# A four-layer graph network on one core: integer indices in the edge records, scatter goals made in two steps, and later stores in the factor pass

## The chip, the cores and the metric

The kernel runs on one core of one Trainium2 chip. The metric is the device time of one launch in microseconds (us), the median of three runs. The engines are named as in the profile: PE (TensorE) with its weight loads PEld, DVE (VectorE), ACT (ScalarE), POOL (GpSimd) and SP (SyncE, which issues DMAs here).

## What is computed

There are 50000 nodes with 128 features, and 25000 edges with a source `src`, a target `dst` (edges come sorted by dst), 128 features and a weight. Four layers follow each other, each on `h = max(layernorm(x), 0)` and each added to x:

```
# layer 0: graph attention, 8 heads of 16
logits = leaky_relu(a_src[src] + a_dst[dst], 0.2)      # a loop edge for every node as well
alpha  = softmax of logits over the edges of one dst
out    = layernorm(segment_sum(h[src] * alpha, dst) @ proj + b)
# layer 1: message passing
e   = mish(nodes[src] + edge_attr @ W_e + b);  agg = segment_sum(e, dst)
out = relu(concat((1+eps)*nodes + agg, g) @ W1 + b1) @ W2 + b2
# layer 2: factor messages
msg = relu(concat(x[src], edge_attr[...]) @ Wm + bm);  agg = segment_sum(msg, src)
out = x + relu(concat(x, agg) @ Wc + bc)
# layer 3: graph convolution
msg = edge_weight * (h @ weight)[dst];  agg = segment_sum(msg, src)
out = layernorm(elu(agg + b))
```

Every layer gathers node rows by an index per edge, sums messages over edges with the same key, and writes one row per key.

## The kernel before, in words

**Stages.** The program is a row of stages, with a barrier between any two: count_keys (H), attention_inputs (A), attention_edges (F0), attention_outputs (B), message_edges (F1), mlp (C), factor_edges (G) and graph_edges (J). The letter is the prefix of the tile names in the profile. H, A, B and C go over nodes; A and C also write the two edge tables in device memory, t_by_dst (edges ordered by dst) and t_by_src (ordered by src). An edge's row there holds a record of 4 numbers, then its 128 features. The record's numbers are all floats before: dst, src, a pointer into a table of first edges (t_ptr) and the weight.

**Edge stages.** F0, F1, G and J go over the edge tables in 49 rounds (GROUPS) of 512 edges (BLK), that is 4 columns (SLOTS) of 128 edges. They share the class Edges (line 1230). A round g, in buffers that are 4 deep (m = g mod 4), goes like this:
- `load` (SP, lines 1254 and 1255) loads the records `rec` and, one edge further on, the keys of the following edges `nxt`. A load into a buffer waits until the users of round g-4 are done.
- `indices` (DVE, line 1275) casts the float indices of the records to integers (`index`), and waits for the load to do it.
- `gather` in `run_pool` (POOL, line 1365; in G `fetch`, line 1392) issues 4 indirect DMAs per table, which gather node rows into `got`. F0 gathers from t_att twice, by src and by dst: 8 per round.
- the stage's own arithmetic: scores, messages, a scan along the sorted edges that sums up runs of equal keys (`scan`), and a transposition back (`back`) into `rows`.
- `goals` (DVE, lines 1286 and 1288) compares each edge's key with the following edge's: only the last edge of a run has its row number as goal, the others get a number out of range. It waits until the scatter of round g-4 has landed, since `goal` is read by it. J has this in three steps: `aims` (comparison), `hold` and `settle` (cast to integers, line 1320).
- `scatter` in `run_pool` (POOL, line 1374) issues 4 indirect DMAs that write the rows to their goals. G has none: it stores dense rows by SP.

**Order.** `pipelined(engine, [(stage, lag), ...], 49, 4)` writes out an engine's program: in turn tau each stage of the list runs once, in the list's order, for round tau minus its lag. The lists are at lines 1462 and 1504 (F1), 1611 and 1683 (G), 1771 and 1829 (J), 1918 and 2007 (F0). POOL runs gather with lag 0 and scatter with lag 6 (11 in J).

**Beside the rounds.** F0's DVE also counts ranks of keys (`ranks`, line 620, four comparisons per round), F1's DVE places edges for the next table. In G, SP issues per round `load`, `second` (features, line 1590), `load_dense` (node rows, two DMAs, 1605), `store_dense` (output rows, two DMAs, 1610, lag 3), `store` (t_x3e, 1595, lag 7) and `keep` (the finished rows for J, into the tail of t_x, 1600, lag 8). Each of the stores waits for the DVE stage that made its tile, and `add` on DVE (lag 6) waits for `keep` of round g-4 before it writes `rows` again.

Of the kernel before, what the change touches and what calls it, by code (L numbers as in the profile page):

```python
# [8 lines left out]
P = 128  # L9
D = 128  # L10
# [198 lines left out]
def count_keys(nc, a, w, t, s):  # L209
# [3 lines left out]
    with ExitStack() as c:  # L213
# [13 lines left out]
        pointed = ph.sem("pointed")  # L227
# [15 lines left out]
                (s["rec"][:, :, 2:4], a["rec_col"]), (s["iotap"][:, :], a["iotap"]), (s["tri"][:, :, :], a["tri"])]  # L243
# [14 lines left out]
        def _(sp):  # L258
# [13 lines left out]
            sp.dma_start(t["ptr"].rearrange("(h p l) o -> p h (l o)", h=2, p=P), jump[:, :, :]).then_inc(cleared, 16)  # L272
# [10 lines left out]
        def _(dve):  # L283
# [8 lines left out]
            for k in range(2):  # L292
                nc.vector.tensor_copy(s["rec"][:, :, k], ints[:, k, :])
# [50 lines left out]
            nc.vector.tensor_tensor(jump[:, :, :], jump[:, :, :], node[:, :, :], ALU.add).then_inc(pointed, 2)  # L344
# [283 lines left out]
class Spread:  # L628
# [3 lines left out]
    def __init__(self, ph, w, s, table, rows, pointers=None, places=None, ranks=None):  # L632
        self.ph, self.nc, self.s, self.table, self.rows, self.pointers, self.places, self.ranks = ph, ph.nc, s, table, rows, pointers, places, ranks
        self.rec, self.place = ph.sb("prec", [P, 4, PAIR, REC + D]), ph.sb("place", [P, 4, PAIR], I32)
# [13 lines left out]
    def placed(self, dve):  # L648

        def stage(g, q, m):  # L650
# [4 lines left out]
            self.nc.vector.tensor_copy(self.rec[:, m, :, 0:REC], self.s["rec"][:, bass.ds(g * PAIR, PAIR), :]).then_inc(self.s_rec, 1)  # L655
        return stage

    def listed(self, dve):

        def stage(g, q, m):  # L660
# [3 lines left out]
            self.nc.vector.tensor_copy(self.rec[:, m, :, 0:REC], self.s["rec"][:, bass.ds(g * PAIR, PAIR), :]).then_inc(self.s_rec, 1)  # L664
        return stage

    def point(self, pool, limit):
        def stage(g, q, m):
# [3 lines left out]
            for j in range(PAIR):  # L672
                self.nc.gpsimd.indirect_dma_start(self.rec[:, m, j, 2:3], None, self.pointers,  # L673
# [54 lines left out]
def attention_inputs(nc, a, w, t, s):  # L728
# [3 lines left out]
    with ExitStack() as c:  # L732
# [8 lines left out]
        sc = Spread(ph, w, s, t["by_dst"], a["edge_attr"], places=pl, ranks=rk)  # L741
# [245 lines left out]
def mlp(nc, a, w, t, s):  # L987


    with ExitStack() as c:  # L990
# [14 lines left out]
        sc = Spread(ph, w, s, t["by_src"], t["factors"], pointers=t["ptr"])  # L1005
# [224 lines left out]
class Edges(Phase):  # L1230
# [3 lines left out]
    def __init__(self, nc, ctx, w, name, table, key, first, second, widths, out=D, turned=True):  # L1234
        super().__init__(nc, ctx, name)
        self.table, self.key, self.fields = table, key, (first, second)
        self.rec, self.nxt = self.sb("rec", [P, 4, SLOTS, 4]), self.sb("nxt", [P, 4, SLOTS])
        self.index, self.goal = self.sb("index", [P, 4, 2, SLOTS], I32), self.sb("goal", [P, 4, SLOTS], I32)
# [7 lines left out]
        self.s_idx, self.s_goal, self.s_k, self.s_kr, self.s_flag, self.s_msg, self.s_scan, self.s_back, self.s_rows, self.s_aim, self.s_held = self.step(  # L1246
            "idx", "goal", "k", "kr", "flag", "msg", "scan", "back", "rows", "aim", "held")


    def load(self, sp, users):  # L1250
        def stage(g, q, m):
            for s in users:
                done(sp, s, g, 4)
            sp.dma_start(self.rec[:, m], self.table[bass.ds(g * BLK, BLK), 0:REC].rearrange("(j p) f -> p j f", p=P)).then_inc(self.loaded[m], 16)
            sp.dma_start(self.nxt[:, m], self.table[bass.ds(g * BLK + 1, BLK), self.key:self.key + 1].rearrange("(j p) f -> p (j f)", p=P),
                         allow_slow_non_contiguous=True).then_inc(self.loaded[m], 16)
# [11 lines left out]
    def indices(self, dve):  # L1268

        def stage(g, q, m):  # L1270
            dve.wait_ge(self.loaded[m], q * 32 + 32)
            reused(dve, self.gathered[m], q * 16 * SLOTS * sum(f is not None for f in self.fields))
            for k, field in enumerate(self.fields):
                if field is not None:
                    last = self.nc.vector.tensor_copy(self.index[:, m, k], self.rec[:, m, :, field])  # L1275
            last.then_inc(self.s_idx, 1)
        return stage

    def goals(self, dve):

        nc, tally = self.nc, Tally(dve, self.own, 1)

        def stage(g, q, m):
            reused(dve, self.scattered[m], q * 16 * SLOTS)
            tally.begin(g)
            tally.inc(nc.vector.tensor_tensor(self.same[:, m], self.nxt[:, m], self.rec[:, m, :, self.key], ALU.is_equal))
            tally.wait()
            nc.vector.scalar_tensor_tensor(self.goal[:, m], self.same[:, m], SKIP, self.rec[:, m, :, self.key],
                                           ALU.mult, ALU.add).then_inc(self.s_goal, 1)
            tally.end()  # L1290
        return stage

    def aims(self, dve, user):
# [3 lines left out]
        def stage(g, q, m):  # L1297
# [850 lines left out]
```

## Time and profile before

| | us |
|---|---|
| median of 3 runs | 4310.83 |
| lowest and highest of the runs | 4309.75 and 4316.53 |
| profiled execution, device time | 4325.84 |
| its span in the trace | 4323.9 |

| stage | from | to | length |
|---|---|---|---|
| H count_keys | 0 | 199 | 199 |
| A attention_inputs | 199 | 652 | 453 |
| F0 attention_edges | 652 | 1520 | 868 |
| B attention_outputs | 1520 | 1868 | 348 |
| F1 message_edges | 1868 | 2458 | 590 |
| C mlp | 2458 | 3343 | 885 |
| G factor_edges | 3343 | 3751 | 408 |
| J graph_edges | 3751 | 4324 | 573 |

The profiled execution stands 15 us above the median of the runs. The page's shares over the whole span (PE 70%, DVE 74%, POOL 68%, ACT 52%) are means over stages with different limits, so each stage is read by itself. In a row of the chain or of a group, "<-issue" is time before an instruction in which its engine waited for nothing that the profile shows.

### The profile page before, as it was taken

How to read it: one execution, taken by the hardware profiler on the slowest of the kernel's cores; microseconds unless marked ns; L12 is line 12 of the kernel's file. 1: busy time of each engine (PE TensorE's matmuls, PEld its weight loads, DVE VectorE, ACT ScalarE, POOL GpSimd, SP SyncE). 2: the span in 40 equal slices, each digit the busy share in tenths (PEclk: the TensorE clock that was granted, in tenths of full speed). 3: DMA queues.
4: the chain of work that ended last, by engine and by line, in shares of the span. 5: the costliest groups of instructions: out<-in, count | busy, mean ns of one | idle time of the engine just before them, and what ended most of it. 6: DMA issues, size and time to landing. Idle time of an engine off the chain costs nothing. (4 is left out here: it accounts for less than half of the span.)

```text
span 4323.9 us, 84033 instructions
## 1 busy us (share of the span) xinstructions
PE 3012.0 (70%) x17474; PEld 2342.6 (54%) x17474; DVE 3218.5 (74%) x12307; ACT 2239.9 (52%) x5694; POOL 2950.9 (68%) x2650
## 2 busy tenths in 40 slices
PE   5488873555555489967777499999997777554342
PEld 4377762222222267755666388888886555333231
DVE  7799986777777668857777488888886788665554
ACT  7577761111111156667777466666664444354544
POOL 5344446777777657747777587777775666477777
PEclk9799995555555589989999799999999999765555
DMA  5299984333333279943343244444443999632231
GB/s 96 84 302 309 308 275 106 86 87 96 92 92 98 56 234 283 284 101 84 84 91 87 73 145 156 151 155 152 153 154 112 258 273 275 163 73 65 67 68 55
DMA packets 780735, 635.93 MB, mean 147 GB/s; under 512 B 309152, under 2 KB 589983, under 8 KB 780628
## 3 DMA queue, kind: packets, MB, share of 16 engines
q1 hardware_dynamic: 705364, 499.14, 40.4%
q0 software_dynamic: 75264, 135.68, 12.1%
q14 instruction: 78, 0.64, 0.1%
q8 instruction: 29, 0.48, 0.0%
HBM read 356.51 MB, written 288.47 MB: 149 GB/s over the span
## 5 line engine op out<-in xcount | busy, mean ns | idle before, releaser
L1365 POOL DMA_INDIRECT F_got<-t_att,F_index x392 | 457.6, 1167 | 143.1 <-issue 118.0
L686 POOL DMA_INDIRECT t_by_dst<-A_prec,A_place x196 | 197.6, 1008 | 279.6 <-DVE A_prec L655 247.7
L1209 PE MATMUL C_psO<-k_w,C_r 128*128 128x128 f32 x3136 | 366.2, 275 | 0.0
L1209 PEld LDWEIGHTS C_psO<-k_w,C_r 128*128 128x128 f32 x3136 | 358.1, 192 | 0.0
L1392 POOL DMA_INDIRECT G_got<-t_x,G_index x196 | 240.9, 1229 | 144.5 <-DVE G_index L1275 97.9
L1365 POOL DMA_INDIRECT J_got<-t_x,J_index x196 | 221.7, 1131 | 108.0 <-issue 57.0
L673 POOL DMA_INDIRECT C_prec<-t_ptr,C_pindex x196 | 230.2, 1174 | 81.2 <-issue 53.5
L1374 POOL DMA_INDIRECT t_sum_dst<-F_rows,F_goal x196 | 228.3, 1165 | 69.1 <-issue 54.9
L1365 POOL DMA_INDIRECT F_got<-t_x,F_index x196 | 205.9, 1051 | 92.2 <-issue 48.2
L1408 PE MATMUL J_psK<-k_ident,J_rec 128*128 128x128 f32 x196 | 51.4, 415 | 298.3 <-ACT J_kr L1431 280.4
L2037 PE MATMUL F_psV<-k_ident,F_v 128*8 128x128 f32 x196 | 49.5, 407 | 296.6 <-DVE F_m L1959 258.5
L1374 POOL DMA_INDIRECT out_x<-J_rows,J_goal x196 | 209.0, 1066 | 59.7 <-issue 53.9
L1374 POOL DMA_INDIRECT t_gat<-F_rows,F_goal x196 | 199.5, 1018 | 72.7 <-issue 58.5
L1186 PE MATMUL C_psH<-C_hT,k_w1h 128*128 128x512 f32 x784 | 248.1, 398 | 0.0
L686 POOL DMA_INDIRECT t_by_src<-C_prec,C_place x196 | 198.2, 1011 | 46.1 <-issue 44.7
L205 ACT ACTIVATE J_h<-J_got 128x128 f32<-128x128 f32 x196 | 80.7, 482 | 241.3 <-DMA J_got<-t_x,J_index 241.2
L1430 ACT ACTIVATE F_kr<-F_kr 128x1 f32<-128x1 f32 x98 | 19.5, 199 | 357.3 <-PE F_psK L1408 357.3
L1408 PEld LDWEIGHTS J_psK<-k_ident,J_rec 128*128 128x128 f32 x196 | 33.8, 211 | 314.9 <-issue 296.7
L585 PE MATMUL F_psL<-F_count,F_hot_t 128*128 128x256 f32 x784 | 199.3, 400 | 5.2 <-DVE F_scr L536 3.9
L585 PE MATMUL A_psL<-A_count,A_hot_t 128*128 128x256 f32 x784 | 202.3, 381 | 0.0
L2037 PEld LDWEIGHTS F_psV<-k_ident,F_v 128*8 128x8 f32 x196 | 18.3, 106 | 327.3 <-issue 319.1
L2064 PE MATMUL F_psB<-k_ident,F_sums 128*128 128x128 f32 x196 | 92.9, 474 | 146.1 <-DVE F_sums L1991 146.1
(330 smaller groups left out, 11036.3 us busy)
## 6 DMA issues: line engine op xcount, KB each, us to landing
t_att<-A_o SPq DMA_DIRECT2D x98, 288.0 KB
t_x<-B_xo SPq DMA_DIRECT2D x98, 260.0 KB, 3.2
C_x<-t_x SPq DMA_DIRECT2D x98, 260.0 KB, 2.7
t_x<-C_xo SPq DMA_DIRECT2D x98, 260.0 KB, 2.7
t_x<-C_xp SPq DMA_DIRECT2D x98, 260.0 KB, 2.1
G_xd<-t_x SPq DMA_DIRECT2D x98, 260.0 KB, 5.1
A_x<-in_x SPq DMA_DIRECT2D x98, 256.0 KB
t_gat<-A_o SPq DMA_DIRECT2D x98, 256.0 KB
```

The source lines that it names most:

```text
L205: last = nc.scalar.activation(out[:, j, 0:D], src[:, j, 0:D], func, bias=shift(j), scale=scale(j))
L585: last = nc.tensor.matmul(self.psL[:, j % 2, 0:LO], self.hot_t[:, b, half, j * P:(j + 1) * P], self.count[:, b, half, :], start=(half == 0 ...
L673: self.nc.gpsimd.indirect_dma_start(self.rec[:, m, j, 2:3], None, self.pointers, bass.IndirectOffsetOnAxis(ap=self.index[:, m, j:j + 1], a ...
L686: self.nc.gpsimd.indirect_dma_start(self.table, bass.IndirectOffsetOnAxis(ap=self.place[:, m, j:j + 1], axis=0), self.rec[:, m, j, :], Non ...
L1186: last = nc.tensor.matmul(psH[:, k], w[left][:, k * P:(k + 1) * P], hT[:, b, right], start=(i == 0), stop=(i == 2))
L1209: last = nc.tensor.matmul(psO[:, j * P:(j + 1) * P], r[:, b, k, j * P:(j + 1) * P], w["w2"][:, k, :], start=(k == 0), stop=(k == 3))
L1365: nc.gpsimd.indirect_dma_start(self.got[k][:, m, j, :], None, x, bass.IndirectOffsetOnAxis(ap=self.index[:, m, k, j:j + 1], axis=0), bound ...
L1374: nc.gpsimd.indirect_dma_start(target, bass.IndirectOffsetOnAxis(ap=self.goal[:, m, j:j + 1], axis=0), self.rows[:, m, j, :], None, bounds ...
L1392: self.nc.gpsimd.indirect_dma_start(self.got[0][:, m, j, :], None, x, bass.IndirectOffsetOnAxis(ap=self.index[:, m, 0, j:j + 1], axis=0), ...
L1408: last = self.nc.tensor.transpose(self.psK[:, j * P:(j + 1) * P], self.rec[:, m, j, self.key:self.key + 1].to_broadcast([P, P]), self.iden ...
L2037: last = nc.tensor.transpose(psV[0:HEADS, j * P:(j + 1) * P], v[:, m % 2, j, :], w["ident"][:, :])
L2064: nc.tensor.transpose(ph.psB[:, j * P:(j + 1) * P], ph.sums[:, m % 2, j * P:(j + 1) * P], w["ident"][:, :])
```

## The change

**Records.** The record's row numbers are written as integers: in t_by_dst dst (float, the key), src and dst (integers), 0; in t_by_src src (float, the key), src (integer), the pointer (integer) and the weight. So count_keys makes two records instead of one (three more copies and one memset of 128x196 on DVE), t_ptr holds integers, and the last addition of the jump table writes integers. `indices` goes away, with its tile and its semaphore: POOL waits for the load itself and reads the integer column of `rec`.

**Goals.** In F0 and F1 `goals` (lag 3) is taken apart into `aims` (the comparison, lag 1) and `settle` (the cast, which waits for the scatter of round g-4, lag 3). In J the lags of `settle`, `hold` and `aims` go from 10, 7 and 3 to 9, 5 and 1. `load` then waits for `aims` instead of `goals`, and for the gather of round g-4, since POOL now reads `rec`.

**Factor pass.** G loads no following keys (it scatters nothing by them), and SP's store_dense, store and keep get the lags 5, 9 and 10.

```diff
 class Edges.load
+            reused(sp, self.gathered[m], q * 16 * SLOTS * sum(f is not None for f in self.fields))
+            self.apart(sp)
             for s in users:
                 done(sp, s, g, 4)
             sp.dma_start(self.rec[:, m], ...)
-            sp.dma_start(self.nxt[:, m], ...)
+            if self.per == 32:
+                sp.dma_start(self.nxt[:, m], ...)
-    def indices(self, dve):
...
-    def goals(self, dve):
...
     def aims(self, dve, user):
+            dve.wait_ge(self.loaded[m], (q + 1) * self.per)
 class Edges.run_pool, fetch
-            done(pool, self.s_idx, g)
+            pool.wait_ge(self.loaded[m], (q + 1) * self.per)
-   ap=self.index[:, m, k, j:j + 1]
+   ap=self.rec[:, m, j, self.fields[k]:self.fields[k] + 1].bitcast(I32)
 F1
-   SP  (ph.load(sp, [ph.s_idx, ph.s_goal, ph.s_k]), 0)
+   SP  (ph.load(sp, [ph.s_aim, ph.s_k]), 0)
-   DVE (ph.indices(dve), 0), ... (ph.goals(dve), 3)
+   DVE (ph.settle(dve, ph.aim, ph.s_aim), 3), (ph.aims(dve, ph.s_goal), 1)
 G
-   SP  (ph.load(sp, [ph.s_idx, ph.s_k]), 0), (second, 0), (load_dense, 0), (store_dense, 3), (store, 7), (keep, 8)
+   SP  (ph.load(sp, [ph.s_k]), 0), (second, 0), (load_dense, 0), (store_dense, 5), (store, 9), (keep, 10)
-   DVE (ph.indices(dve), 0)
 J
-   SP  (ph.load(sp, [ph.s_idx, ph.s_aim, ph.s_k, s_hw]), 0)
+   SP  (ph.load(sp, [ph.s_aim, ph.s_k, s_hw]), 0)
     def weigh(g, q, m):
+                dve.wait_ge(ph.loaded[m], (q + 1) * ph.per)
-   DVE (ph.indices(dve), 0), ... (settle 10), (hold 7), (aims 3)
+   DVE ... (settle 9), (hold 5), (aims 1)
 F0
-   SP  (ph.load(sp, [ph.s_idx, ph.s_goal, ph.s_k]), 0)
+   SP  (ph.load(sp, [ph.s_aim, ph.s_k]), 0)
-   DVE (ph.indices(dve), 0), ... (ph.goals(dve), 3), (scan, 4), (rk.ranks(dve), 1)
+   DVE ... (ph.settle(dve, ph.aim, ph.s_aim), 3), (ph.aims(dve, ph.s_goal), 1), (scan, 4), (rk.ranks(dve), 1)
 count_keys
+   nc.vector.tensor_copy(s["rec"][:, k, :, 1].bitcast(I32), ints[:, 0, :])      (k = 0, 1)
+   nc.vector.tensor_copy(s["rec"][:, 1, :, 2].bitcast(I32), ints[:, 1, :])
+   nc.vector.memset(s["rec"][:, 1, :, 3], 0.0)
```

DVE in F0, from the products to the next turn's first differences, before (F_t and F_phs are the products with the gathered rows, F_dsum and F_sums the two scans, F_rscr the rank counts):

```order
L1981 TENSOR_TENSOR F_t<-F_got,F_p 128x512
L1982 TENSOR_TENSOR F_phs<-F_got,F_p 128x512
L1286 TENSOR_TENSOR F_same<-F_nxt,F_rec 128x4
L1288 SCALAR_TENSOR_TENSOR F_goal<-F_same,F_rec 128x4
L1990 SCALAR_TENSOR_TENSOR F_dsum<-F_r,F_dsum,F_psP 8x512
L1991 SCALAR_TENSOR_TENSOR F_sums<-F_rS,F_sums,F_psM 128x512
L620 SCALAR_TENSOR_TENSOR F_rscr,k_before<-F_krow,k_key,k_tri 128x128
L620 SCALAR_TENSOR_TENSOR F_rscr,k_before<-F_krow,k_key,k_tri 128x256
L620 SCALAR_TENSOR_TENSOR F_rscr,k_before<-F_krow,k_key,k_tri 128x384
L620 SCALAR_TENSOR_TENSOR F_rscr,k_before<-F_krow,k_key,k_tri 128x512
```

The same place after the change:

```order
L1965 TENSOR_TENSOR F_t<-F_got,F_p 128x512
L1966 TENSOR_TENSOR F_phs<-F_got,F_p 128x512
L1303 CAST F_goal<-F_aim 128x4
L1283 TENSOR_TENSOR F_same<-F_nxt,F_rec 128x4
L1285 SCALAR_TENSOR_TENSOR F_aim<-F_same,F_rec 128x4
L1974 SCALAR_TENSOR_TENSOR F_dsum<-F_r,F_dsum,F_psP 8x512
L1975 SCALAR_TENSOR_TENSOR F_sums<-F_rS,F_sums,F_psM 128x512
L623 SCALAR_TENSOR_TENSOR F_rscr,k_before<-F_krow,k_key,k_tri 128x128
L623 SCALAR_TENSOR_TENSOR F_rscr,k_before<-F_krow,k_key,k_tri 128x256
L623 SCALAR_TENSOR_TENSOR F_rscr,k_before<-F_krow,k_key,k_tri 128x384
L623 SCALAR_TENSOR_TENSOR F_rscr,k_before<-F_krow,k_key,k_tri 128x512
```

Between the products and the scans stands one small instruction more, and the two casts to `index`, which came after the rank counts, are gone.

SP's queue in G, at the turn in which the first store of finished rows (t_x) appears, before:

```order
L1254 DMA G_rec<-t_by_src 128x4x4
L1255 DMA G_nxt<-t_by_src 128x4x1
L1590 DMA G_got<-t_by_src 128x4x128
L1605 DMA G_xd<-t_x 128x520 x2
L1610 DMA out_x<-G_od 128x512 x2
L1595 DMA t_x3e<-G_xs 128x4x128
L1600 DMA t_x<-G_rows 128x4x130
```

After the change, where this is two turns later:

```order
L1260 DMA G_rec<-t_by_src 128x4x4
L1573 DMA G_got<-t_by_src 128x4x128
L1588 DMA G_xd<-t_x 128x520 x2
L1593 DMA out_x<-G_od 128x512 x2
L1578 DMA t_x3e<-G_xs 128x4x128
L1583 DMA t_x<-G_rows 128x4x130
```

One load per round is gone, and the stores in one turn belong to rounds two earlier than before, relative to the loads.

## Rows read from the trace of the kernel before

**Rows 1.** Windows by stage (F0, F1, G, J): span, busy time by engine, PEclk, DMA share, GB/s.

```profile
core 0: us, PE busy (x) PEld busy (x) DVE busy (x) ACT busy (x) POOL busy (x), PEclk, DMA share, GB/s
652.00:1520.00 868.00, 425.71 (x1470) 236.30 (x1470) 609.13 (x1572) 102.22 (x246) 657.14 (x588) 0.50 0.34 89
1868.00:2458.00 590.00, 425.33 (x2255) 335.75 (x2254) 397.13 (x1274) 413.74 (x785) 434.21 (x392) 0.89 0.37 82
3343.00:3751.00 408.00, 295.19 (x1617) 210.51 (x1617) 339.29 (x933) 179.35 (x441) 240.88 (x196) 0.91 0.97 255
3751.00:4324.00 573.00, 214.11 (x833) 160.35 (x833) 307.59 (x982) 273.58 (x736) 430.68 (x392) 0.57 0.29 64
```

**Rows 2.** POOL's groups: busy us, mean ns | idle before, and releasers.

```profile
L1365 POOL DMA_INDIRECT F_got<-t_att,F_index x392 | 457.6, 1167 | 143.1 <-issue 118.0 <-DVE F_index L1275 25.1
...
L1374 POOL DMA_INDIRECT t_sum_dst<-F_rows,F_goal x196 | 228.3, 1165 | 69.1 <-issue 54.9 <-ACT F_rows L1349 6.8 <-DVE F_index L1275 4.3
L1365 POOL DMA_INDIRECT J_got<-t_x,J_index x196 | 221.7, 1131 | 108.0 <-issue 57.0 <-DVE J_index L1275 50.6 <-DVE J_rows L1828 0.3
```

**Rows 3.** POOL's waits in F0, F1 and J: us in total, times, longest us.

```profile
POOL F_got L1365 <- DVE F_index L1275: 25.1, 5, 18.4
...
POOL F_got L1365 <- DVE F_index L1275: 34.2, 6, 18.8
...
POOL J_got L1365 <- DVE J_index L1275: 50.6, 8, 42.8
```

**Rows 4.** DVE's waits in F1 (two rows), G (one) and J (two), as above.

```profile
DVE F_index L1275 <- DMA F_nxt<-t_by_dst: 79.7, 49, 4.7
DVE F_same L1286 <- DMA t_sum_dst<-F_rows,F_goal: 61.8, 42, 3.7
...
DVE G_index L1275 <- DMA G_nxt<-t_by_src: 41.8, 39, 5.0
...
DVE J_h L1783 <- ACT J_h L205: 113.1, 39, 6.7
DVE J_index L1275 <- DMA J_nxt<-t_by_src: 88.1, 48, 4.2
```

**Rows 5.** Timeline of DVE in F0, two places: start us, length us, instruction.

```profile
992.65 0.60 DVE L620 SCALAR_TENSOR_TENSOR F_rscr<-F_krow,k_key,k_tri 128x384 bf16<-128x384 int32 x1
...
993.19 0.73 DVE L620 SCALAR_TENSOR_TENSOR F_rscr<-F_krow,k_key,k_tri 128x512 bf16<-128x512 int32 x1
...
1005.74 0.67 DVE L1982 TENSOR_TENSOR F_phs<-F_got,F_p 128x512 f32<-128x512 f32 x1
1006.34 0.14 DVE L1286 TENSOR_TENSOR F_same<-F_nxt,F_rec 128x4 f32<-128x4 f32 x1
1006.52 0.17 DVE L1288 SCALAR_TENSOR_TENSOR F_goal<-F_same,F_rec 128x4 int32<-128x4 f32 x1
1006.70 1.27 DVE L1990 TENSOR_TENSOR_SCAN F_dsum<-F_r,F_dsum,F_psP 8x512 f32<-8x512 f32 x1
```

**Rows 6.** Timeline of POOL at the same places.

```profile
991.88 1.01 POOL L1365 DMA_INDIRECT F_got<-t_att,F_index  x1 [0.30 <-issue]
993.19 1.62 POOL L1365 DMA_INDIRECT F_got<-t_att,F_index  x1 [0.30 <-issue]
...
1005.74 1.59 POOL L1365 DMA_INDIRECT F_got<-t_att,F_index  x1 [0.31 <-issue]
```

**Rows 7.** Window of the middle of G, with the columns of rows 1.

```profile
3420.00:3690.00 270.00, 208.15 (x1144) 149.06 (x1145) 241.07 (x657) 127.26 (x312) 174.11 (x139) 0.94 1.05 274
```

**Rows 8.** DMA in J, 1.5 us (4008.4 to 4009.9) with one load of following keys.

```profile
q1 hardware_dynamic: 528, 0.01, 19.4%
```

**Rows 9.** DMA issues in G: KB each, median us from issue to landing.

```profile
t_x<-G_rows SPq DMA_DIRECT2D x49, 260.0 KB, 7.1
```

**Rows 10.** One group in H: durations min/median/max in ns, first and last start, form.

```profile
L293 DVE CAST k_rec<-k_ints x2: 337/338/339, 21.5 to 22.1; 128x196 f32<-128x196 int32 x2
```

More of the change, by code:

```diff
@@ L343, in _ @@
             dve.wait_ge(pointed, 4)
[L344 removed]
+            nc.vector.tensor_tensor(whole[:, :, :], jump[:, :, :], node[:, :, :], ALU.add).then_inc(pointed, 2)
             dve.wait_ge(loaded, 16 * len(loads))
@@ L1230, with __init__ @@
 class Edges(Phase):
-    def __init__(self, nc, ctx, w, name, table, key, first, second, widths, out=D, turned=True):
+    def __init__(self, nc, ctx, w, name, table, key, first, second, widths, out=D, turned=True, follows=True):
         super().__init__(nc, ctx, name)
-        self.table, self.key, self.fields = table, key, (first, second)
+        self.table, self.key, self.fields, self.per = table, key, (first, second), 32 if follows else 16
         self.rec, self.nxt = self.sb("rec", [P, 4, SLOTS, 4]), self.sb("nxt", [P, 4, SLOTS])
-        self.index, self.goal = self.sb("index", [P, 4, 2, SLOTS], I32), self.sb("goal", [P, 4, SLOTS], I32)
+        self.goal = self.sb("goal", [P, 4, SLOTS], I32)
         self.same, self.aim, self.held = self.sb("same", [P, 4, SLOTS]), self.sb("aim", [P, 4, SLOTS]), self.sb("held", [P, 4, SLOTS])
@@ L1265, in zero @@
         return stage
-    def indices(self, dve):
[L1270 to L1277, printed above, removed]
-    def goals(self, dve):
[L1281 to L1291, printed above, removed]
     def aims(self, dve, user):
@@ L1386, in gather @@
         def gather(g, q, m):
-            done(pool, self.s_idx, g)
+            pool.wait_ge(self.loaded[m], (q + 1) * self.per)
             for s in users:
@@ L1610, in store_dense @@
                     sp.dma_start(blocks4(out, g * PAIR * BLK + u * BLK), od[:, m, u]).then_inc(finished[m], 16)
-            pipelined(sp, [(ph.load(sp, [ph.s_idx, ph.s_k]), 0), (second, 0), (load_dense, 0), (store_dense, 3), (store, 7), (keep, 8)], GROUPS, 4)
+            pipelined(sp, [(ph.load(sp, [ph.s_k]), 0), (second, 0), (load_dense, 0), (store_dense, 5), (store, 9), (keep, 10)], GROUPS, 4)
             for m in range(4):
@@ L1828, in add @@
                 nc.vector.tensor_tensor(ph.rows[:, m], y[:, b], xs[:, m], ALU.add).then_inc(ph.s_rows, 1)
-            pipelined(dve, [(ph.indices(dve), 0), (scale, 9), (weigh, 2), (scan, 4), (gain, 10), (elu, 7), (add, 10), (ph.flags(dve, ph.s_scan), 3),
-                            (ph.settle(dve, ph.held, ph.s_held), 10), (ph.hold(dve), 7), (ph.aims(dve, ph.s_held), 3), (stats, 7), (aggregate, 7)], GROUPS, 4)
+            pipelined(dve, [(scale, 9), (weigh, 2), (scan, 4), (gain, 10), (elu, 7), (add, 10), (ph.flags(dve, ph.s_scan), 3),
+                            (ph.settle(dve, ph.held, ph.s_held), 9), (ph.hold(dve), 5), (ph.aims(dve, ph.s_held), 1), (stats, 7), (aggregate, 7)], GROUPS, 4)
         @block.scalar
```

64 lines of the change are left out of this document (33 added, 31 removed).

## Prediction

> **What bounds the kernel now.** I read the windows by stage first, since every edge stage has its own limit. In F0, F1 and J the limit is POOL [rows 1]. Each of its indirect DMAs has 0.30 us of issue ahead of it [rows 6], so F0's 588 of them take 657.1 + 588 x 0.30 = 833 of 868 us, F1's 392 take 434.2 + 118 = 552 of 590, J's 392 take 430.7 + 118 = 548 of 573. The reader should see that POOL is about full there, while DVE works 397 of 590 us in F1 and 308 of 573 in J. G is different: POOL is busy for 241 of 408 us, the DMA share is 0.97, and 1.05 in its middle, at 274 GB/s [rows 1, 7]. So G is limited by DMA, with DVE (339 us) next.
>
> Next come the waits. POOL waits for the index cast only 5 to 8 times per stage, and most of that is one long wait, the stage change, which stays [rows 3]. DVE waits for loads in every round of F1, G and J (79.7, 41.8, 88.1 us) [rows 4]. In F1 and J those waits cost nothing in the steady part, since POOL is the limit there; DVE's other waits (61.8 us for scatters in F1, 113.1 us for ACT in J) take the slack over [rows 4].
>
> Last, POOL's durations. An undisturbed gather takes 1.01 us, but in F0 the mean is 1167 ns [rows 2, 6], that is 392 x 0.157 = 61 us of stretch, about two stretched gathers per round. The two timelines show where: the gather from 993.19 lasts 1.62 us because it began while DVE ran its largest rank count (993.19 to 993.92), the one from 1005.74 lasts 1.59 because it began with DVE's second product (1005.74 to 1006.41). The one from 991.88, begun 0.77 us before the third rank count, is not stretched [rows 5, 6]. A gather that begins inside such a DVE instruction (128x512, both inputs in SBUF) is held until about 0.1 us before its end. By the Trainium skill (SBUF — State Buffer, "Who interferes with whom"), a DVE instruction with two SBUF inputs contends with a GpSimd instruction that reads SBUF; the rows agree, 1.59 and 1.62 us against 1.01.
>
> **The change, part by part.**
>
> *Records (H).* Three copies and one memset of 128x196 are added on DVE, a copy of that shape taking 338 ns [rows 10]: about **+1 us**, all on the path at most. Reading a strided integer column in place of a packed one I cost at 0; the ends are 0 and a few us, hidden by nothing on POOL.
>
> *F0, fill.* POOL no longer waits for DVE's casts. Of 25.1 us the one of 18.4 is the stage change and stays, so **−6.7** [rows 3]. Ends: 0 and −6.7.
>
> *F0, steady.* The limit stays POOL; what can change is its stretch. Before the scans DVE gets `settle`, a third small instruction; two such take 1006.70 − 1006.34 = 0.36 us, so one is 0.18 [rows 5]. Scans and rank counts shift later by 0.18 us against the products, which are tied to the gathers. The third rank count then lies at 992.83 to 993.43, and POOL's start at 993.19 falls into it, held until about 993.33: 0.14 us in place of 0.61. That saves 0.47 us per round; over 49 − 6 = 43 rounds (scatters begin six rounds in) **−20**. The other stretch, at the second product, lies ahead of the edit in the round and stays. The two casts that go stood behind the rank counts, where DVE waits anyway. Ends: −61 if all stretch goes, +0.6 x 43 = +26 if one more gather per round is caught.
>
> *F1.* POOL's waits in the fill come to 34.2 − 18.8 = 15.4 us [rows 3]. They are shared with DVE's load wait, 79.7/49 = 1.6 us per round [rows 4]; I take four rounds of fill, **−6.5**, with ends 0 and −15.4. Steady: `aims` and the cast change places with `goals`, one small instruction each, and `settle` now takes the scatter wait. I take POOL's period as unchanged, 0. Ends: a scatter takes 1165 ns here against about 1.0 [rows 2], 196 x 0.16 = 31 us of stretch, so −31, and +29 for one more per round (49 x 0.6).
>
> *J.* Fill: 50.6 − 42.8 = 7.8 us go, **−7.8** [rows 3]. Steady 0: DVE is tied to ACT's h (113.1 us of waits), which hangs on the gathers [rows 4], and the lags of `settle`, `hold` and `aims` only move small instructions. The new wait of `weigh` for the record is covered, since the gather that it follows needed that record. Ends: −24 (196 x (1131 − 1010) ns [rows 2]) and +29.
>
> *G.* One load per round goes. Its price is read in J, where DMA is nearly empty: 528 packets take 19.4% of 16 engines in 1.5 us, 0.29 us [rows 8]. Where DMA is the limit each of these counts: 49 x 0.29 = **−14**. The other end is DVE's pace. Its busy time less the casts (49 x 0.17 [rows 5] = 8) and its idle time other than for loads (408 − 339 − 42 = 27) make 331 + 27 = 358, so −50 [rows 1, 4]. At the near end stands 0: the later lags could give the time back. `keep` stores `rows` some round and a bit before `add` of four rounds on wants the buffer; a store takes 7.1 us from issue to landing [rows 9], a round 270/(139/4) = 7.8 us [rows 7]. That is under one us of slack, and what is queued behind a late `add` is everything on DVE. On SP the queue gains: `store_dense` two turns later waits for output tiles made two rounds earlier, so loads stand less behind it. I take −14, since DMA at a share of 1.05 is what the rows show.
>
> By the Trainium skill (SBUF — State Buffer, "A bandwidth-pool intuition that's wrong"), HBM gives a core about 358 GB/s; by that, G's DMA would have room, and only its waits would count. The best that G shows is 274 GB/s at a full share [rows 7], and no row of it reaches the page's figure.
>
> **Sum.** +1 − 6.7 − 20 − 6.5 − 7.8 − 14 = −54, rounded −55. The profiled execution took 4325.84 us (span 4323.9) and would become 4271; it stands 15 us above the median of the runs, 4310.83. The saving is carried over as it is: **4256 us**.
>
> **Rivals.**
>
> *Slower: POOL caught more often.* Each indirect DMA that begins inside a large DVE instruction costs about 0.6 us [rows 6]. The edit shifts DVE's instructions in F0, F1 and J. If one more is caught per round in each (3 x 49 = 147, +85 us with 0.58 each) and F0's −20 fails, the other 35 us of saving stand against it: 4311 − 35 + 85 = 4361. It decides from 35/0.58 = 60 more catches on. For it: in F0 phases of 0.1 us decide. Against it: F1's and J's DVE are tied to POOL's own DMAs as before. Chance 0.08.
>
> *F0 and G give nothing.* The load that goes was not what held G (DVE, `keep`, or other transfers are as late), and F0's pattern settles elsewhere with the same stretch. Left are −6.7 − 6.5 − 7.8 + 1 = −20: 4291. For it: 0.29 us of small packets may hide beside large ones. Chance 0.24.
>
> *G goes to DVE's pace.* Stores two rounds later and loads issued earlier clear DVE's 41.8 us of waits [rows 4] altogether: −50 in place of −14, so −90 in all, 4220. For it: part of the 1.05 share is many transfers queued on the same engines, not work. Against it: G moves 255 GB/s x 408 us = 104 MB [rows 1]; in 358 us that would be 290 GB/s, over what its middle shows. By the skill's 358 GB/s this would be the likelier. Chance 0.20.
>
> *The loads come no earlier.* The new wait for the gather of round g−4 holds `load` as long as `goals` did. The fills stay, and 4311 follows. Against it: `aims` is two rounds ahead of `goals`, and that gather is past by then. Chance 0.06.
>
> *For the collision term alone:* the skill's same section infers that a tensor_tensor leaves descriptor generation alone. By that F0's −20 would be nothing and the time 4276; the gather of 1.59 us beside such an instruction [rows 5, 6] speaks against it.
>
> **How the numbers follow.** Forecast 0.42, rivals 0.08, 0.24, 0.20, 0.06. What a measurement of this kernel can tell from no change is about 0.2%, 8.6 us. Faster holds the forecast and the two rivals below 4302: 0.86. Same 0.06, slower 0.08. The range goes from 4212 (G at DVE's pace and 8 us more from F0's or F1's stretch) to 4300 (the weakest of the faster cases, with 9 us to spare); outside it lie the slower and the unchanged case, 0.14, and some of the tails.
>
> **What would show it.** Right: F0's window 25 to 30 us shorter, with the gather mean near 1115 ns (1167 − 20/392) and one stretched gather per round in place of two; POOL's waits ahead of its first gathers down to the stage change; G some 14 us shorter, still at a DMA share near 1; F1 and J 6 to 8 us shorter each. Wrong: F0's gather mean at or above 1167; G below 370 us or not shorter; DVE in G waiting for t_x stores; F1's or J's mean durations on POOL changed by over 50 ns; H longer by more than some us.

## The result and the profile after

The changed kernel takes **4263.73 us** (median of 4 runs, 4261.16 to 4264.68) against 4311.75 of the kernel before in its 4 runs. The ratio is 0.9886, 95% interval 0.9873 to 0.9898: 48 us less, where 55 were forecast (the terms themselves add up to 54). The time lies in the range that was given. That the sum came out nearly right is in part luck: only one of its larger terms did so for its own reason, and F0, which gave nothing, was made up for by J and G, which gave 10 and 9 us more than forecast.

The profile of before on which the sum was made came from an execution that was 15 us long. So the kernel before was profiled again, and the stages of its second profile (span 4308.9) are the ones to compare. The windows of F1, G and J in that one, with the columns of [rows 1]:

```profile
1865.00:2453.00 588.00, 422.48 (x2255) 333.36 (x2254) 395.71 (x1274) 413.51 (x785) 431.61 (x392) 0.89 0.36 82
3338.00:3739.00 401.00, 289.77 (x1617) 205.44 (x1617) 338.42 (x933) 178.83 (x441) 240.72 (x196) 0.92 0.97 260
3739.00:4309.00 570.00, 214.51 (x833) 160.30 (x833) 307.21 (x982) 273.58 (x736) 428.38 (x392) 0.56 0.28 64
```

And F0, F1, G and J in the changed kernel (span 4261.9):

```profile
653.00:1520.00 867.00, 425.87 (x1470) 236.42 (x1470) 604.59 (x1523) 102.28 (x246) 661.36 (x588) 0.50 0.32 89
1868.00:2449.00 581.00, 415.24 (x2255) 328.20 (x2254) 393.99 (x1274) 412.93 (x785) 427.43 (x392) 0.91 0.36 83
3332.00:3710.00 378.00, 279.62 (x1617) 199.17 (x1617) 331.48 (x884) 175.39 (x441) 211.02 (x196) 0.94 0.98 276
3710.00:4262.00 552.00, 210.38 (x833) 157.85 (x833) 306.15 (x933) 272.83 (x736) 415.28 (x392) 0.58 0.28 66
```

F0 lost 1 us (868 to 867), F1 7, G 23, J 18. The stages over nodes make up the rest: F0 begins at 653 in place of 649, and C is 2 us shorter. POOL's groups in the changed kernel, which answer to [rows 2]:

```profile
L1348 POOL DMA_INDIRECT F_got<-t_att,F_rec x392 | 461.5, 1177 | 137.2 <-issue 119.3 <-DMA F_nxt<-t_by_dst 17.9
...
L1357 POOL DMA_INDIRECT t_sum_dst<-F_rows,F_goal x196 | 220.6, 1126 | 75.2 <-issue 59.5 <-ACT F_rows L1332 15.1 <-DMA t_sum_dst<-F_rows,F_goal 0.6
L1348 POOL DMA_INDIRECT J_got<-t_x,J_rec x196 | 214.6, 1095 | 108.5 <-issue 58.2 <-DMA J_nxt<-t_by_src 49.7 <-DVE J_rows L1812 0.3
...
L1357 POOL DMA_INDIRECT out_x<-J_rows,J_goal x196 | 200.7, 1024 | 59.7 <-issue 58.5 <-DVE J_goal L1303 0.6 <-DMA out_x<-J_rows,J_goal 0.6
```

F0's gathers are stretched more than before (1167 to 1177 ns, where 1115 was expected and 1167 or more was named as a sign of being wrong); J's, on which nothing was counted, are stretched less (1131 to 1095). In F0 and J the waits ahead of POOL's gathers are down to the stage change, as in [rows 3] without their fill. (J's stage change itself is longer, 49.1 us in place of 42.8, since G's last stores now come two turns later.)

```profile
POOL F_got L1348 <- DMA F_nxt<-t_by_dst: 17.9, 1, 17.9
...
POOL J_got L1348 <- DMA J_nxt<-t_by_src: 49.7, 3, 49.1
```

Why F0's term failed stands in one round of its timeline, DVE first, then POOL:

```profile
1003.51 0.15 DVE L1303 CAST F_goal<-F_aim 128x4 int32<-128x4 f32 x1
1003.58 0.15 DVE L1283 TENSOR_TENSOR F_same<-F_nxt,F_rec 128x4 f32<-128x4 f32 x1
...
1003.93 1.27 DVE L1974 TENSOR_TENSOR_SCAN F_dsum<-F_r,F_dsum,F_psP 8x512 f32<-8x512 f32 x1
...
1006.96 0.60 DVE L623 SCALAR_TENSOR_TENSOR F_rscr<-F_krow,k_key,k_tri 128x384 bf16<-128x384 int32 x1
1007.50 0.73 DVE L623 SCALAR_TENSOR_TENSOR F_rscr<-F_krow,k_key,k_tri 128x512 bf16<-128x512 int32 x1
```

```profile
1006.11 1.01 POOL L1348 DMA_INDIRECT F_got<-t_att,F_rec  x1 [0.30 <-issue]
1007.42 1.70 POOL L1348 DMA_INDIRECT F_got<-t_att,F_rec  x1 [0.30 <-issue]
```

The cast and the comparison don't depend on each other and start 0.07 us apart, so the scans stand 0.42 us behind the products in place of 0.36 [rows 5]: the shift is 0.06, not 0.18. And the gather from 1007.42 began in the third count, as forecast for the larger shift, but was not let go at its end: it ended 0.89 us after the *fourth* count (1008.23), just as the gather in [rows 6] that began with the fourth. So the rule that a gather is held to 0.1 us before the end of the instruction in which it begins (the hold rule) has to be read here with the end of the last of two counts that follow each other without a gap.

### The profile page after: what moved, and what is told of

Its sections match the earlier page's. It is cut to its first block and busy times, and to the rows that moved or that the text cites. A ratio compares the mean times of both kernels' runs of the same rounds, so it can differ in the third digit from the quotient of the medians.

```text
span 4261.9 us, 83830 instructions
## 1 busy us (share of the span) xinstructions
PE 2982.2 (70%) x17474; PEld 2321.9 (54%) x17474; DVE 3204.5 (75%) x12164; ACT 2235.2 (52%) x5694; POOL 2903.9 (68%) x2650
## 5 line engine op out<-in xcount | busy, mean ns | idle before, releaser
L1348 POOL DMA_INDIRECT F_got<-t_att,F_rec x392 | 461.5, 1177 | 137.2 <-issue 119.3
L1375 POOL DMA_INDIRECT G_got<-t_x,G_rec x196 | 211.0, 1077 | 137.8 <-DMA G_rec<-t_by_src 85.3
L1348 POOL DMA_INDIRECT J_got<-t_x,J_rec x196 | 214.6, 1095 | 108.5 <-issue 58.2
L1357 POOL DMA_INDIRECT t_sum_dst<-F_rows,F_goal x196 | 220.6, 1126 | 75.2 <-issue 59.5
L1348 POOL DMA_INDIRECT F_got<-t_x,F_rec x196 | 206.8, 1055 | 83.4 <-issue 53.7
```

Source lines behind the costliest of these rows:

```text
L1348: nc.gpsimd.indirect_dma_start(self.got[k][:, m, j, :], None, x, bass.IndirectOffsetOnAxis(ap=self.rec[:, m, j, self.fields[k]:self.fields ...
L1357: nc.gpsimd.indirect_dma_start(target, bass.IndirectOffsetOnAxis(ap=self.goal[:, m, j:j + 1], axis=0), self.rows[:, m, j, :], None, bounds ...
L1375: self.nc.gpsimd.indirect_dma_start(self.got[0][:, m, j, :], None, x, bass.IndirectOffsetOnAxis(ap=self.rec[:, m, j, self.fields[0]:self.f ...
```

## The experiments

All stage lengths below run from the first gather to POOL's last DMA of the stage, read from the timelines of POOL. They belong to one profiled execution, the times to the median of all: the first profile of before took 4325.84 us, that of stage_a 4280.15, 11 us under its median. The kernel before, run beside each group of kernels, took 4310.5 to 4318.8.

| kernel | time, us | F0 | F1 | G | J |
|---|---|---|---|---|---|
| before, first profile | 4311.75 | 854.5 | 576.7 | 365.9 | 555.6 |
| before, second profile | 4310.91 | 853.7 | 575.0 | 359.7 | 552.6 |
| changed | 4263.73 | 853.0 | 567.4 | 329.8 | 534.5 |
| old_lags | 4270.44 | 863.5 | 551.3 | 333.1 | 550.5 |
| g_keys | 4281.46 | 852.9 | 566.7 | 347.9 | 534.7 |
| f0_shift | 4267.98 | 857.8 | 566.4 | 329.1 | 536.0 |
| stage_a | 4291.09 | 845.7 | 560.5 | 349.0 | 548.3 |
| stage_b | 4333.77 | 849.7 | 551.1 | 335.8 | 625.8 |
| stage_c | 4241.63 | 846.2 | 550.9 | 336.7 | 536.4 |
| weave_1 | 4242.21 | 850.9 | 549.5 | 330.2 | 532.3 |
| weave_2 | 4242.18 | 849.7 | 550.3 | 335.7 | 534.7 |
| weave_3 | 4204.00 | 802.9 | 553.5 | 332.2 | 535.2 |
| weave_4 | 4196.64 | 800.0 | 552.2 | 333.2 | 533.0 |

Since barriers part the stages, one kernel can carry an edit in each of them. Where a stage isn't edited its lengths also show what repeats: J 532 to 536, G 329 to 333 (333 to 337 with the old lags).

**The kernel before, again** (before_again).

> The kernel before, unchanged, for a second profile. Its first profiled execution (4325.84 us) stood 15 us over its median. If those 15 us belong to one stage, the second profile shows a total near 4311 and one stage shorter by about 15 us: J or G, whose POOL stretch differs most from the changed kernel's. If they are spread, every stage is a little shorter. From the first gather to POOL's last DMA of a stage the first profile has F0 854.5, F1 576.7, G 365.9, J 555.6 us.

4310.91 us. G is 6 us shorter, J 3, F1 2, and F0 starts 3 earlier: the long execution was spread, most of it in G.

**The old lags** (old_lags).

```diff
 F0, F1
-  SP (ph.load(sp, [ph.s_aim, ph.s_k]), 0)      DVE (settle, 3), (aims, 1)
+  SP (ph.load(sp, [ph.s_goal, ph.s_k]), 0)     DVE (aims, 3), (settle, 3)
 G
-  (store_dense, 5), (store, 9), (keep, 10)
+  (store_dense, 3), (store, 7), (keep, 8)
 J
-  (settle, 9), (hold, 5), (aims, 1)
+  (settle, 10), (hold, 7), (aims, 3)
```

> The changed kernel with the old lags: aims in F0 and F1 at lag 3, just ahead of settle, and load waiting for settle; G's stores at 3, 7, 8; J's settle, hold, aims at 10, 7, 3. Integer indices stay, and G still loads no keys. Theory of the prediction (G gains by the key loads that are gone; the lags only move small instructions): G within 5 us of the changed kernel's 329.8, J within 3 of 534.5, F1 back by the fill, 5 to 9 us on 567.4, F0 within 5 of 853; in all 4264 to 4280. Rival (G gains by its later stores, J by the place of its small instructions): G 345 or more, J 545 or more, in all 4295 or more.

Neither fits. G goes nearly by the first theory (333.1). Over all kernels without the key loads its later stores do show, but on both sides: POOL's part of G takes 329.1 to 333.2 us with them (five kernels) and 333.1 to 336.7 with the old lags (four), while from G's last gather to J's first it takes 47.5 to 49.1 us with them and 41.2 to 42.1 without, since the last stores come two turns later. From G's first gather to J's first it is 377 to 381 against 375 to 379: the later stores are worth nothing. J goes by the rival (550.5): nearly all of its gain hangs on the lags. F1 is *faster* with the old lags, 551.3 against 567.4, which neither expected; F0 is 10 us slower, 7 of it stretch and the rest two waits in the fill. The place where J's gain comes from is the landing of a round's last gather. Here POOL's last gather of a round, SP's loads and ACT's start on its result, changed kernel:

```profile
3999.12 1.01 POOL L1348 DMA_INDIRECT J_got<-t_x,J_rec  x1 [0.30 <-issue]
...
3996.68 0.37 SPq L1753 DMA_DIRECT2D J_xs<-t_x3e  x1
3998.06 0.37 SPq L1260 DMA_DIRECT2D J_rec<-t_by_src  x1
3998.62 0.37 SPq L1262 DMA_DIRECT2D J_nxt<-t_by_src  x1
...
4001.67 1.65 ACT L205 ACTIVATE J_h<-J_got 128x128 f32<-128x128 f32 x4 [5.06 <-DMA J_got<-t_x,J_rec]
```

The same place with the old lags, with the two POOL DMAs that are held next:

```profile
4000.47 1.01 POOL L1348 DMA_INDIRECT J_got<-t_x,J_rec  x1 [0.31 <-issue]
...
3999.51 0.37 SPq L1260 DMA_DIRECT2D J_rec<-t_by_src  x1
4000.08 0.37 SPq L1262 DMA_DIRECT2D J_nxt<-t_by_src  x1
4000.79 0.37 SPq L1753 DMA_DIRECT2D J_xs<-t_x3e  x1
...
4003.82 1.65 ACT L205 ACTIVATE J_h<-J_got 128x128 f32<-128x128 f32 x4 [5.87 <-DMA J_got<-t_x,J_rec]
...
4005.69 1.35 POOL L1357 DMA_INDIRECT out_x<-J_rows,J_goal  x1 [0.30 <-issue]
4007.34 1.57 POOL L1348 DMA_INDIRECT J_got<-t_x,J_rec  x1 [0.30 <-issue]
```

With the old lags ACT starts 4003.82 − 4001.48 = 2.34 us after the last gather's end, in the changed kernel 4001.67 − 4000.13 = 1.54. Over 34 rounds from the middle the medians are 2.25 and 1.63, in the two profiles of before 2.34 and 2.29. The small loads (8 KB of records, 2 KB of keys) are issued at nearly the same place in both, some 1.0 and 0.4 to 0.5 us ahead of the last gather. What moved is the load of 256 KB, J_xs: with the old lags it stands right behind them, 0.3 us after the last gather's start, as in both profiles of before; in the changed kernel it goes out 2.4 us ahead of that gather. So DVE's round stands 0.6 to 0.7 us later against POOL's, and two POOL DMAs per round begin inside DVE's large instructions: 11.2 us per round in place of 10.7.

In F1 it is the other way round. There DVE's `settle` waits for the last scatter; changed kernel (POOL, SP, DVE):

```profile
2210.28 0.97 POOL L1357 DMA_INDIRECT t_sum_dst<-F_rows,F_goal  x1 [0.30 <-issue]
...
2208.84 0.37 SPq L1260 DMA_DIRECT2D F_rec<-t_by_dst  x1
2209.40 0.37 SPq L1262 DMA_DIRECT2D F_nxt<-t_by_dst  x1
2210.03 0.37 SPq L1444 DMA_DIRECT2D F_got<-t_by_dst  x1
2210.68 0.34 SPq L495 DMA_DIRECT2D F_hrow<-t_hi_src  x1
...
2214.41 0.17 DVE L1303 CAST F_goal<-F_aim 128x4 int32<-128x4 f32 x1 [3.54 <-DMA t_sum_dst<-F_rows,F_goal]
```

The changed kernel issues its loads around that scatter, which lands late (3.16 us here; 1.25 to 4.0 and median 2.31 over 34 rounds from the middle). With the old lags loads are issued after `settle` (2210.89 behind 2210.54) and the median is 1.3, before 1.27. Here the small loads and the two of 256 KB (F_got, F_hrow) move together. The landings over 2.9 us all lie in rounds in which F_got was issued 0.2 to 0.7 us ahead of the scatter, those under 1.8 in rounds in which it came at least 0.6 us after the scatter's start, or no load was left. What the late landing costs is stretch again, since DVE's round moves: the scatters' mean is 1126 ns in the changed kernel and 1014 with the old lags, the gathers' 1055 and 1091.

**The following keys in G** (g_keys).

```diff
-  ph = Edges(nc, c, w, "G", ..., turned=False, follows=False)
+  ph = Edges(nc, c, w, "G", ..., turned=False)
```

> The changed kernel, but G loads the following keys again (49 loads more, nothing reads them; POOL and PE wait for them with the records). Theory of the prediction (DMA is the limit in G, a key load costs 0.29 us of its engines): G 14 us longer, 344 in place of 329.8, and the total 4278. Rival (G now runs at DVE's pace and the key loads hide): G within 4 us, total 4264 to 4268. Other stages as in the changed kernel.

G goes from 329.8 to 347.9: 18 us, 0.37 per load, somewhat over the 0.29 that was read in J [rows 8]. Packets and bytes of the stage, in the second profile of before and in the changed kernel:

```profile
DMA packets 163868, 104.23 MB, mean 260 GB/s; under 512 B 60368, under 2 KB 135632, under 8 KB 163856
```

```profile
DMA packets 137997, 104.14 MB, mean 276 GB/s; under 512 B 34496, under 2 KB 109760, under 8 KB 137984
```

The same bytes, 16% fewer packets, and G at a DMA share of 0.98 in place of 0.97. The slack of `keep` was as tight as the prediction had it. In the changed kernel DVE waits for it in 17 rounds, with the key loads in 35. The prediction named such waits as a sign of being wrong; G gained all the same:

```profile
DVE G_rows L1642 <- DMA t_x<-G_rows: 8.1, 17, 1.2
```

```profile
DVE G_rows L1642 <- DMA t_x<-G_rows: 23.7, 35, 2.0
```

**A shift in F0** (f0_shift).

```diff
+  def pad(g, q, m):
+      for k in range(3):
+          nc.vector.tensor_copy(ph.held[:, k], s["iotap"][:, :])
-  (ph.aims(dve, ph.s_goal), 1), (scan, 4)
+  (ph.aims(dve, ph.s_goal), 1), (pad, 0), (scan, 4)
```

> The changed kernel with three independent copies of 128x4 on DVE in F0 between aims and the scans, so that scans and rank counts stand about 0.2 us later against the products. By the rule in the prediction (a gather is held to 0.1 us before the end of the DVE instruction in which it starts) the gather that now takes 1.70 us starts 0.24 us before the release of the third count and takes 1.25: F0 shorter by 0.45 x 43 = 19 us, near 834. Rival: back to back instructions with two SBUF inputs hold it without a gap, to the end of the fourth count: it takes about 1.9 us and F0 is 8 us longer, near 861.

F0 is 4.8 us longer: the prediction's rule (−19) falls, and the rival's direction holds (+8 expected). The gather's mean goes from 1177 to 1188 ns. One round, DVE and then POOL:

```profile
1010.12 0.73 DVE L623 SCALAR_TENSOR_TENSOR F_rscr<-F_krow,k_key,k_tri 128x512 bf16<-128x512 int32 x1
...
1009.94 1.81 POOL L1348 DMA_INDIRECT F_got<-t_att,F_rec  x1 [0.30 <-issue]
```

The scans stand 0.54 us behind the products here, so the shift against before is the 0.18 that the prediction counted on. The gather begins in the third count (1009.58 to 1010.18) and yet ends 0.90 us after the fourth. So it is the rule that failed, and the right shift would not have saved the term.

**One edit in each stage** (stage_a).

```diff
 F0  -  (settle, 3), (aims, 1), (scan, 4), (ranks, 1)
     +  (scan, 4), (ranks, 1), (settle, 3), (aims, 1)
 F1  -  (ph.load(sp, [ph.s_aim, ph.s_k]), 0)
     +  (ph.load(sp, [ph.s_goal, ph.s_k]), 0)
 J   -  (ph.load(sp, [ph.s_aim, ph.s_k, s_hw]), 0)
     +  (ph.load(sp, [ph.s_aim, ph.s_k, s_hw, ph.s_flag]), 0)
 G   load
     +  reused(sp, self.extra[m], q * 16)
     +  sp.dma_start(self.nxt[:, m], ...).then_inc(self.extra[m], 16)
```

> The changed kernel with one edit in each of four stages, read stage by stage (first gather to POOL's last DMA; changed kernel: F0 853.0, F1 567.4, G 329.8, J 534.5 us). F0: settle and aims go behind the rank counts, so the counts stand 0.42 us earlier. F1: only the load waits for settle again, DVE's order stays. J: the load also waits for flags of four rounds before, which brings it to where the old lags had it, DVE's order stays. G: the following keys are loaded, on a semaphore that nobody waits for in the rounds. Phase theory (loads in flight delay the landing of an indirect DMA, that moves DVE's round against POOL's, and DVE instructions with two SBUF inputs, back to back, hold a POOL DMA to 0.1 us before the end of the last): F0 a gather starts with the first count and is held 1.6 us, period 17.1 to 18.1, near 893; F1 near 551, the scatter's landing back from 2.3 to 1.3 us; J near 550, ACT's h 2.3 us after the last gather in place of 1.6. Rival (what counts is the order of DVE's small instructions): F0 by the prediction's rule 20 us shorter, 833; F1 567 and J 534 unchanged. G: 348 if the key loads cost DMA time, 330 if only the wait for them cost.

J: 548.3, with 1.98 us to ACT's start and J_xs issued 0.3 us ahead of the last gather. DVE's order is untouched, so the time of the loads alone carries 14 of J's 18 us. F1: the landing is back at 1.3 us and the stage 7 us shorter; the other 9 us to 551 come with `aims` at lag 3 and ahead of `settle`. G: 349.0 with only SP, four rounds later, waiting for the keys, so what they cost is transfer, not the wait. F0 misses: 845.7, neither 893 nor 833. A gather then starts right at the end of the first, short count and gets through between it and the second, unheld. Working the hold rule through a round's traced times, which is what the expectations call a replay, was too fine at 0.01 us for that.

**Woven orders in F0, and a delay in J** (stage_b, stage_c). The lists of DVE in F0, with the counts and the two products and scans as stages of their own:

```diff
 stage_b
+  exponents, r1, r4, finish, r3, logits, scan S, flags, maximum, product 1, settle, aims, scan d, product 2, r2
 stage_c
+  exponents, r4, r3, finish, r1, logits, flags, maximum, scan d, product 2, settle, aims, r2, scan S, product 1
 stage_b, J, ahead of weigh's product
+  for k in range(10):
+      nc.vector.tensor_copy(spare[:, k], w["ident"][:, 0:SLOTS])
```

> F0: DVE's order woven so that no two large instructions with two SBUF inputs stand back to back where a POOL DMA starts: exponents, counts 1 and 4, finish, count 3, logits, scan of sums, flags, maximum, first product, settle and aims, scan of denominators, second product, count 2. F1 and G with the old lags. J: ten copies of 128x4 (about 0.75 us) on DVE ahead of weigh, where DVE has 3.7 us idle per round. Phase theory: F0's period 17.1 to about 15.9, F0 near 803, the gather mean near 1.03 us; J longer by up to 15 us, since h stands 0.75 us later against POOL, as with the old lags. Rival (POOL's stretch doesn't come from DVE's order; DVE's idle time hides pads): F0 853, J 534. F1 551, G 333 as with the old lags. Total by the phase theory, from 4264: -50 (F0), -16 (F1), +15 (J): 4213.

> F0: another woven order: exponents, counts 4 and 3, finish, count 1, logits, flags, maximum, scan of denominators, second product, settle and aims, count 2, scan of sums, first product. F1 and G with the old lags, J as changed. Phase theory: F0's period about 16.0, F0 near 806; F1 551, G 333, J 534; total 4264 - 47 - 16 = 4201. Rival: F0 853, total 4248.

F0 gets only 3 to 7 us. J shows what a run of DVE instructions can cost, at six times the expected price (+91 us): a delay of 0.8 us on an engine with 3.7 us of idle time. DVE, then POOL, in stage_b:

```profile
4007.05 0.67 DVE L1810 TENSOR_TENSOR J_y<-J_y,k_g 128x512 f32<-128x512 f32 x1
...
4008.84 0.69 DVE L1314 TENSOR_TENSOR J_flag<-J_kr 128x512 f32<-128x512 f32 x1
```

```profile
4007.09 3.38 POOL L1350 DMA_INDIRECT J_got<-t_x,J_rec  x1 [0.30 <-issue]
```

The gather begins 0.04 us into the first of four large instructions that follow each other without a gap and ends 0.94 us after the last of them (4009.53). Here the gather is not let in between, in 37 of 38 rounds. The Trainium skill (SBUF — State Buffer, "Who interferes with whom") infers that a tensor_tensor doesn't stall descriptor generation. Here such instructions hold a gather for 2.4 us; but a gather also reads its row numbers from SBUF, and no run here tells the two apart, so the inference is neither confirmed nor refuted.

Not every run holds as one. In the changed kernel the same gather begins in the first of the same instructions (DVE, then POOL):

```profile
4005.15 0.67 DVE L1805 TENSOR_TENSOR J_y<-J_y,k_g 128x512 f32<-128x512 f32 x1
4005.73 0.68 DVE L1782 SCALAR_TENSOR_TENSOR J_u<-J_e,J_rz 128x512 f32<-128x512 f32 x1
4006.34 0.68 DVE L1812 TENSOR_TENSOR J_rows<-J_y,J_xs 128x512 f32<-128x512 f32 x1
...
4005.61 1.15 POOL L1348 DMA_INDIRECT J_got<-t_x,J_rec  x1 [0.30 <-issue]
```

It ends 0.94 us after the *first* of the three, though the second follows without a gap, and so in 37 of 40 such rounds. What differs to the eye in stage_b is that the fourth, J_flag, follows at once, and not 0.2 us later. In F0 two counts in a row held as one in 40 of 40 steady rounds of the changed kernel. What decides is open.

In stage_c one gather per round was held that the replay had not: it began during the scan of denominators, with a product right behind (DVE, then POOL):

```profile
1000.80 1.26 DVE L1988 TENSOR_TENSOR_SCAN F_dsum<-F_r,F_dsum,F_psP 8x512 f32<-8x512 f32 x1
1001.99 0.65 DVE L1970 TENSOR_TENSOR F_phs<-F_got,F_p 128x512 f32<-128x512 f32 x1
```

```profile
1001.40 2.15 POOL L1350 DMA_INDIRECT F_got<-t_att,F_rec  x1 [0.30 <-issue]
```

**Two more orders, and the cast in G** (weave_1, weave_2).

```diff
 weave_1
+  exponents, r1, product 1, finish, r3, logits, scan d, flags, maximum, product 2, settle, aims, scan S, r2, r4
+  G, DVE, lag 0: wait for loaded and gathered, cast rec to a tile that nobody reads
 weave_2
+  exponents, r1, r4, finish, product 1, logits, scan S, flags, maximum, product 2, settle, aims, scan d, r2, r3
```

> Two edits on the changed kernel beside F1 with the old lags (551). F0: a third woven order of DVE: exponents, count 1, first product, finish, count 3, logits, scan of denominators, flags, maximum, second product, settle and aims, scan of sums, counts 2 and 4. Replaying the hold rule with one addition (a product queued right behind a scan takes the port already during the scan) gives a period of about 16.0 in place of 17.1, F0 near 805; the rival (F0's period hangs on something besides stretch) gives 845 to 853. G (new lags, no keys): DVE casts the record's index again at the head of its turn and waits there for the load and the gather of four rounds before, POOL does not wait for the cast. If DVE's wait at the head of the turn was the part of G's gain that the key loads don't explain (11 us), G goes from 330 to about 341; if it was POOL's wait for DVE, G stays within 4 us of 330.

> F0: a fourth woven order: exponents, counts 1 and 4, finish, first product, logits, scan of sums, flags, maximum, second product, settle and aims, scan of denominators, counts 2 and 3. Replay of the hold rule: period near 16.0, F0 near 806; rival 845 to 853. F1 with the old lags 551, G with the old lags 330 to 337, J as changed 534. Total by the replay 4264 - 47 - 16 = 4201, by the rival 4242 to 4248.

F0 by the rival again, 850.9 and 849.7. But in weave_1 the gathers are nearly undisturbed (mean 1046 ns), and one scatter per round takes 2.1 to 2.2 us: it too began in the scan of denominators, with `flags` right behind. G stays at 330.2, so DVE's cast by itself costs nothing. That leaves POOL's wait for DVE, which no run tests alone.

**The two scans together** (weave_3, weave_4).

```diff
 weave_3
+  exponents, r1, product 1, finish, r3, logits, flags, maximum, product 2, settle, aims, scan d, scan S, r2, r4
 weave_4
+  exponents, product 1, r2, finish, r3, logits, flags, maximum, product 2, settle, aims, r1, scan d, scan S, r4
```

> The changed kernel with F1's old lags and, in F0, the third woven order with the scan of denominators put back directly ahead of the scan of sums: exponents, count 1, first product, finish, count 3, logits, flags, maximum, second product, settle and aims, scan of denominators, scan of sums, counts 2 and 4. In the third and fourth orders the one POOL DMA per round that was held by more than 0.3 us had started during the scan of denominators with a large two-input instruction right behind it. If that pair is what holds it, F0's period goes from 17.1 to about 15.9 and F0 from 853 to about 801; total 4264 - 52 - 16 = 4196. If something else sets F0's period (DVE's and PE's own chain), F0 stays at 845 to 853 and the total at 4242 to 4248.

> As weave_3 with another order that keeps the two scans together: exponents, first product, count 2, finish, count 3, logits, flags, maximum, second product, settle and aims, count 1, scan of denominators, scan of sums, count 4. The replay gives a period of about 16.0, F0 near 806, total near 4201; rival as in weave_3.

F0 802.9 and 800.0, as the replay said (801 and 806). In F0, weave_3 differs from weave_1 only in the place of the scan of denominators, so that place is worth 48 us. The whole kernel takes 4204.00 us (ratio to before, 4318.78 beside it, 0.9736, 0.9722 to 0.9749) and 4196.64 us (0.9716, 0.9701 to 0.9730). F0's gathers in weave_4:

```profile
L1350 POOL DMA_INDIRECT F_got<-t_att,F_rec x392 | 409.7, 1045 | 137.3 <-issue 119.0 <-DMA F_nxt<-t_by_dst 18.0 <-DVE F_rows L2010 0.3
```

392 x (1177 − 1045) ns = 52 us, nearly all of F0's gain of 53 over the changed kernel.

## Why the prediction was right, and where it was wrong

- **What bounds it.** POOL in F0, F1 and J, DMA in G: right. Nearly every microsecond won or lost in F0, F1 and J, fill apart, was stretch of POOL's DMAs, and G answered to packets.
- **G, −14.** Right in mechanism, mis-sized. The stage's window is 23 us shorter: POOL's part by 30, with 7 lost behind its last gather to the later stores. The key loads are 18 of it (g_keys, stage_a), 0.37 us each in place of the 0.29 read in J, where DMA was nearly empty. The other 5 are put down to POOL no longer waiting for DVE by elimination, and are not shown: the lags, gain and loss together, and the cast by itself (weave_1) gave nothing. The rival "to DVE's pace" had the direction; "G gives nothing" fell.
- **F0, steady, −20.** Wrong, at the step "held until about 993.33". The shift was 0.06 us and not 0.18, since independent small instructions start 0.07 us apart; but f0_shift shows that the forecast's shift would not have helped. What failed is the rule: the gather was held on through the fourth count, which follows the third without a gap. In place of the −20 the stretch grew by 392 x (1177 − 1169) ns = 3 us against the second profile of before (1169 ns).
- **F0, fill, −6.7.** The waits went, as the profile shows, but the first seven rounds are only 3.2 us shorter than in the second profile of before (89.0 to 85.8 us), and the stretch took that back.
- **F1, −6.5.** The size is right (7), the reason is not. The fill gave 3 us (the first eight periods, 72.1 to 69.2). "I take POOL's period as unchanged" failed on both sides, and the two nearly cancel, which is luck. With the old lags the integer records, with the comparison and the cast apart, give 551 us, 24 less than before. The new order and lag of `aims` took 9 of that back (stage_a against old_lags), and the earlier loads 7 (stage_a) by delaying the scatter's landing.
- **J, −7.8.** Wrong in place, low in size. The first eight periods are alike (43.1 and 42.8 us in the second profile of before and after). The fill waits lie just behind them, 5.9 us in three; they went, but gathers in the same rounds are held longer, and over twelve periods 2 us are left of it (76.9 to 75.0). The other 16 come from "steady 0: ... the lags only move small instructions". They move the loads too, since `load` waits for `aims` and J_xs stands behind it in SP's order, and 14 us follow from the time of the loads alone (stage_a).
- **H, +1.** F0's first gather comes at 658.9 us, against 658.3 and 655.4 in the two profiles of before, and H's last instruction ends at 175.5 against 174.7 and 173.8. That fits +1, but the two profiles of before differ by as much.
- **The slower rival**, more POOL DMAs held, did not come with this change, but stage_b shows what such holds can cost: 91 us in J.

Still open: why a POOL DMA that begins in the scan of denominators is held when a large two-input instruction follows and not when the scan of sums does; why a run of instructions holds as one in F0 and in stage_b's J, and not in the J of the other kernels; and by what a load delays the landing of an indirect DMA.

## What to carry to other kernels

When POOL issues many indirect DMAs and is the limit, look for its long ones in the timeline and order DVE so that large instructions with two SBUF inputs don't stand back to back where POOL's next DMA begins, and try the order, since the rule isn't complete: here that was worth 53 us in F0, more than the whole change. A load that is moved to "run further ahead" also moves what stands behind it in SP's queue; check which indirect DMA is in flight at that moment and who waits for its landing. And price a small-packet load in the stage where it will be missed, not where DMA is idle.

## What was not expected of the hardware

- A POOL gather that begins in a run of four DVE instructions without a gap takes 3.38 us in place of 1.01: the run holds it as one, where one such instruction alone held it for at most 0.6. In the changed kernel a run of three of the same instructions lets it in after the first, in 37 of 40 rounds.
- An indirect DMA lands later when SP's loads are issued around it: 2.31 us in place of 1.3 after the last scatter in F1, 2.25 in place of 1.63 after the last gather in J. In J it goes with the place of the 256 KB load (2.4 us ahead of the last gather: 1.63; 0.3 ahead: 1.98; 0.3 after its start: 2.25 to 2.34), while the small loads hardly moved between the first and the last; in F1 the loads move together.
- A load of 512 four-byte keys costs 0.37 us of a stage that is limited by DMA.
